# Who issues the loads of row blocks 9 to 15, and the order of work at the change of passes and at the end

## The edit

SP issues both halves of every first-pass load with a row block above 8; ScalarE skips them. ScalarE's issues of the second pass's first loads into the three plain buffers are put behind the last high part of the first pass, five units apart at least. Second-pass transposes stand 18 units ahead instead of 20. The store of the next-to-last row block (row block 7) is issued by SP, after a semaphore from GpSimd, instead of by GpSimd.

```diff
+SECOND_AHEAD = 18
...
+    last_high = max(u for u in hi_at if u < first_unit[NB])
+
+    sp_alone = [g for g in groups if not g.second and g.r > UPPER_TO]
     for g in groups[len(upper):]:
+        if g in sp_alone:
+            continue
         at = max(at + 5, free_at(g)) if taken_over(g) else max(at, free_at(g))
+        if g.second and place[g.n] < NBUF and not before[g.n].second:
+
+            at = max(at + 5, last_high + 1)
         loads_at.setdefault(at, []).append(g)
...
-        far = g.second or g.r <= UPPER_TO
+        far = g.r <= UPPER_TO
         for a, b in g.pieces:
-            at = max(at, g.first - (FAR_AHEAD if far else TURN_AHEAD) + a * len(g.cols))
+            ahead_by = SECOND_AHEAD if g.second else FAR_AHEAD if far else TURN_AHEAD
+            at = max(at, g.first - ahead_by + a * len(g.cols))
             turn_at.setdefault(at, []).append((g, a, b))
...
             for g in groups:
                 load_group(sp, g, 0)
+                if g in sp_alone:
+                    load_group(sp, g, 1)
+            r = jobs[-2][1]
+            sp.wait_ge(y_ready, 1)
+            for q in range(4):
+                sp.dma_start(out_rows[r // 2, r % 2, q], y[q * Q:(q + 1) * Q]).then_inc(last_stored, 16)
             store_last(sp, 0)
-            sp.wait_ge(last_stored, 64)
+            sp.wait_ge(last_stored, 128)
...
                 step(norm(g, step, y[:, :, :], inv_root))
+                if j == NJ - 2:
+
+                    pool.sem_inc(y_ready, 1)
+                    return
                 for q in range(4):
                     pool.dma_start(out_rows[r // 2, r % 2, q], y[q * Q:(q + 1) * Q]).then_inc(y_stored, 16)
```

More of the change, by code:

```diff
@@ L348, in build @@
         y_stored = sem("y_stored")
+        y_ready = sem("y_ready")
         pool_step = sem("pool_step")
```

## What the kernel has to compute

```python
def layer0(x, adj, w, W_agg):
    agg = relu((adj @ x) @ W_agg)
    s = sigmoid(w)[:, None]
    return s * agg + (1.0 - s) * x

def layer1(x, adj, weight):
    adj_norm = adj / sum(adj, axis=1, keepdims=True)
    return relu(adj_norm @ (x @ weight)) + 1e-4

x = layernorm(x + layer0(x, adj, w, W_agg))
x = layernorm(x + layer1(x, adj, weight))
```

## Where the time went without the edit

| | |
|---|---|
| median of 3 runs | 1646.76 us (1646.68 to 1650.91) |
| profiled execution, its time | 1648.38 us |
| profiled execution, its span | 1646.6 us |
| TensorE (PE) matmul busy | 1598.4 us (97%) |
| VectorE (DVE) busy | 1397.4 us (85%) |
| ScalarE (ACT) busy | 445.9 us (27%) |
| GpSimd (POOL) busy | 668.7 us (41%) |
| DMA | 436.54 MB, mean 265 GB/s |

### Profiler output for the unedited kernel

How to read it: one execution, slowest core, us unless ns; L and a number is a source line. 1 busy time by engine, 2 the same in 40 slices (tenths; PEclk the granted TensorE clock), 3 DMA queues, 4 the chain that set the end, 5 groups by cost and what they waited for, 6 DMA issues and landing times.

```text
span 1646.6 us, 16395 instructions
## 1 busy us (share of the span) xinstructions
PE 1598.4 (97%) x5610; PEld 1038.6 (63%) x5610; DVE 1397.4 (85%) x853; ACT 445.9 (27%) x551; POOL 668.7 (41%) x961
## 2 busy tenths in 40 slices
PE   6999999999999999999999999999899999999996
PEld 2344565766677777677777777887455555555553
DVE  5667898998899978988898989889598889989894
ACT  0000232332333333333333433342112112212221
POOL 4004745045062332505050505056317455755575
PEclk9999999999999999999999999999999999999998
DMA  9999999999899498888787777779999999999990
GB/s 300 326 328 348 307 294 288 265 273 262 237 255 266 126 243 201 238 214 243 204 218 207 203 205 209 180 186 252 304 345 348 328 340 351 347 351 349 347 295 20
DMA packets 450817, 436.54 MB, mean 265 GB/s; under 512 B 29296, under 2 KB 447984, under 8 KB 450736
## 3 DMA queue, kind: packets, MB, share of 16 engines
q1 hardware_dynamic: 222560, 212.00, 46.3%
q10 hardware_dynamic: 222992, 212.19, 44.4%
q0 software_dynamic: 5184, 11.31, 2.0%
HBM read 427.52 MB, written 7.86 MB: 264 GB/s over the span
## 4 chain that ended last, share of the span: by engine, by line
PE 81%; DVE 9%; DMA 5%; ACTq 3%; ACT 1%; issue 0%; SPq 0%; DVEq 0%
PE sums L488 80%; DMA a_full<-adj 4%; DVE a_full L623 3%; DVE a_lo L628 3%; ACTq L450 3%; PE fin L544 2%; DVE in_x_hi L623 1%; DMA in_z_lo<-adj 1%; DVE in_z_lo L623 1%; DVE x_hi L628 1%; ACT a_hi L561 0%; ACTq L455 0%; DVE z_hi L628 0%; DVE in_z_hi L623 0%; ACT act_out L590 0%
## 5 line engine op out<-in xcount | busy, mean ns | idle before, releaser
L623 DVE STREAM_TRANSPOSE a_full<-a_full 128x2048 f32<-128x2048 f32 (+1 forms) x262 | 589.1, 2257 | 81.2 <-DMA a_full<-adj 81.0
L488 PE MATMUL sums<-a_full,x_full 128*128 128x512 f32 x872 | 389.7, 595 | 17.6 <-DVE a_full L623 17.6
L561 ACT ACTIVATE a_hi<-a_full 128x1024 fp32r<-128x1024 f32 x194 | 200.9, 1054 | 469.0 <-PE sums L488 252.3
L628 DVE TENSOR_TENSOR a_lo<-a_full,a_hi 128x1024 fp32r<-128x1024 f32 x194 | 258.1, 1343 | 64.3 <-ACT a_hi L561 63.9
L488 PEld LDWEIGHTS sums<-a_full,x_full 128*128 128x128 f32 x872 | 165.1, 191 | 203.2 <-issue 191.3
L488 PE MATMUL sums<-a_lo,x_hi 128*128 128x512 f32 x532 | 214.0, 402 | 0.2 <-DVE a_lo L628 0.2
L784 POOL DMA_DIRECT2D partial<-part x14 | 9.2, 660 | 486.4 <-ACT part L576 485.8
L488 PE MATMUL sums<-a_lo,z_hi 128*128 128x512 f32 x476 | 191.5, 402 | 4.9 <-DVE a_lo L628 4.8
L488 PE MATMUL sums<-a_hi,z_lo 128*128 128x512 f32 x440 | 192.2, 437 | 0.0
L488 PE MATMUL sums<-a_hi,z_hi 128*128 128x512 f32 x440 | 173.1, 393 | 0.0
L488 PE MATMUL sums<-a_hi,x_lo 128*128 128x512 f32 x384 | 164.4, 428 | 4.4 <-ACT a_hi L561 4.4
(11 more groups left out here) (113 smaller groups left out, 2166.2 us busy)
## 6 DMA issues: line engine op xcount, KB each, us to landing
a_full<-adj SPq DMA_DIRECT2D x516, 256.0 KB, 7.7
a_full<-adj ACTq DMA_DIRECT2D x516, 256.0 KB, 8.5
in_z_hi<-adj SPq DMA_DIRECT2D x100, 256.0 KB, 9.9
in_z_hi<-adj ACTq DMA_DIRECT2D x100, 256.0 KB, 10.9
in_z_lo<-adj SPq DMA_DIRECT2D x96, 256.0 KB, 9.8
in_z_lo<-adj ACTq DMA_DIRECT2D x96, 256.0 KB, 10.8
in_x_hi<-adj SPq DMA_DIRECT2D x84, 256.0 KB, 11.2
in_x_hi<-adj ACTq DMA_DIRECT2D x84, 256.0 KB, 12.0
```

What stands on the lines that cost most here:

```text
L488: return nc.tensor.matmul(dst, left, right, start=start, stop=False, skip_group_check=True)
L561: nc.scalar.activation(high_of(pair), pair_of(room(unit.group), unit), ACT.Copy).then_inc(hi_done, 1)
L623: nc.vector.transpose(piece, piece).then_inc(turned, 1)
L628: nc.vector.tensor_tensor(pair_of(room(unit.group, low=True), unit), pair_of(room(unit.group), unit), high_of(pair).bitcast(F32), ALU.subtract
```

## A guess before measuring

The prediction took TensorE to bound the kernel where the change acts. Its terms summed as 1646.8 - 4 - 1.5 + 1.5 - 0.3, about 1642.5 us, range 1637 to 1651.

## On the chip

Run time went up by 2.8%.

The changed kernel took 1694.47 us (1692.35 to 1696.91, 4 runs) beside 1647.8 us before (1646.68 to 1650.91, 4 runs): a ratio of 1.0284, 95% interval 1.0272 to 1.0296, about 47 us slower. The profiled execution has a span of 1695.1 us.

A forecast was written before the change was run, and what follows sets the result against it.

The forecast's parts named there:

- The loads from one queue: Row blocks 9 to 15: second half leaves about 1.9 us later, TensorE mostly has slack; 1.5 us added.
- That TensorE, busy 98.92 of 100 us between 900 and 1000 us, left little to gain there: Row blocks 9 to 14: fewer load issues on ScalarE give back little more than the one missing microsecond.
- The hole at the change of passes: From 1100 to 1200 us TensorE is 8.4 us idle; the change removes one cause and eases another.
- The wait for the high part behind ScalarE's issues: Change of passes: 4.4 us wait for a high part made by ScalarE is removed, worth 4 us.
- the wait for low parts: Change of passes: 4.0 us wait on VectorE eased by second-pass transposes two units later, worth 1 to 2 us.
- The 5 to 6 us forecast: Change of passes: 4 us from the high-part wait plus 1 to 2 us from the low-part wait.
- The store at the end: Kernel end: moving the next-to-last block's store to SP lies off the path, worth 0 to 0.5 us.
- The strongest way to the other side: Seven blocks: later second half stalls transposes and TensorE once or twice each, about 1 us; 1655 us; slower had 0.18.
- the hole would be shifted and not closed: Change of passes, within the 1655 us slower case: the idle hole is only shifted, not closed.

The follow-up runs named there:

- without the load part: Against the kernel before, the whole change except that ScalarE still issues its halves of the loads in row blocks 9 to 15: 1645.36 us, ratio 0.9983.
- load part alone: Against the kernel before, only SP issuing both halves of all loads of row blocks 9 to 15, everything else as before: 1685.99 us, ratio 1.0238.

## Looking back

### Why the prediction was wrong

The prediction was 1642.5 us (1637 to 1651), the measured time is 1694.47 us beside 1647.8 us, and the direction was wrong too. Point by point:

**The loads from one queue: the step that failed.** The prediction counted 1.9 us more until the second half of a load leaves, said that TensorE mostly has slack for that except at a few group boundaries, and charged 1.5 us. Measured with the loads alone changed: 38.7 us of the 47. The slack is not there. With three buffers a load starts only when a buffer comes free, and the first transpose stands so close behind it that VectorE already waited for loads 39.1 us in this stretch before the change (92.9 us after). The main cause of the slowdown is that the first half of every tile in row blocks 9 to 15 is complete later: it needs transfers from both halves of the partitions, and SP, which issued first all of one half and then the other, has it complete only with its sixth transfer. At one change of row blocks the time from free buffer to first transpose went from 7.2 to 10.1 us. Two runs show that this is the main cause. With SP alone but the four transfers of the first half-tile issued first, the kernel took 1658.55 us: some 28 of the 38.7 us came back by order. With both queues kept and only the start of each load put off by two units of TensorE, it took 1686.6 us, although the two queues moved at full rate and rested in between. So late data alone is dear. That this total is close to the 1685.99 us of the loads from SP alone is in part chance: up to the end of row block 14 it lost 23 us against 34 us, and the rest in row block 15.

**That TensorE, busy 98.92 of 100 us between 900 and 1000 us, left little to gain there** stands, but TensorE was also said to have slack for a later load. A busy share near 100% says what an earlier load could give back; it says nothing of what a later one costs. The line that spoke to that was VectorE's repeated wait for loaded tiles, which the sum did not use.

**The hole at the change of passes.** The wait for the high part behind ScalarE's issues did go, as said (4.4 to 0.9 us without the load part), and the wait for low parts fell a little (4.0 to 3.2 us). The 5 to 6 us forecast were still not earned. The idle time moved from 1140 to 1180 us, where it fell by 5.4 us, to the 40 us behind, where it rose by 4.1 us. ScalarE now issues the second pass's first loads in one row behind the last high part of the first pass, and the next high part waits behind that row. On the chain that ended last, from the small product behind row block 15 to the one behind the next row block, ScalarE's load issues take 4.7 us before, 11.3 us without the load part, and 16.2 us with the whole change. So the wait came back behind the same kind of issues; no run put them elsewhere.

**The store at the end** was called worth 0 to 0.5 us. In the two profiles in which SP issues the next-to-last store, the end follows the last store's issue after 4.2 and 4.4 us; in the six in which GpSimd does, after 5.7 to 7.5 us. Without the load part the kernel is 0.9983 (0.9968 to 0.9997) of before. So the term was too small by some 1 to 3 us: the chain up to the last issue was read, not what comes behind it.

**The strongest way to the other side** named the right mechanism, transposes stalled by the later second half, at 1655 us. It was mis-sized by some 30 us: it priced one or two stalls of about 1 us in each row block, where the later first half-tile alone lengthened the way from free buffer to transpose by 2.9 us at one place, and loads stood on the chain that ended last 12 times instead of 5 between 560 and 1150 us. That the hole would be shifted and not closed came true.

**What stays open.** The whole change lost about 8 us more than its load part alone, although its other parts alone gain 2 us. The profiles, one of each kernel, show where, by the small product behind each row block. With both queues kept, the other parts shorten row block 15 by 9.7 us (84.8 us instead of 94.5 us) and lengthen the row block behind it by 6.4 us (60.8 us instead of 54.4 us). With SP alone they do not shorten row block 15 (94.4 us against 93.8 us with the load part alone), and they lengthen the one behind it by 8.8 us (62.7 us against 53.9 us). So what they cost is paid both times, and what they earn is gone when SP issues the loads. In both of these profiles with SP alone a load of the second pass on SP's queue, 14.7 and 14.8 us long, stands on the chain in row block 15, and none does in the kernel before; whether that is why was not tried. Also, 10 us of the load part remained when the pieces were put in order; whether by the lower rate of one queue or the later second piece was not told apart.

### What to carry to other kernels

Before taking a queue away from a load, count how many transfers must be issued before the first consumer can start, and order them by the consumer's pieces rather than by partition halves: the order alone was worth some 28 us here. A TensorE at 99% is no sign of slack upstream; look at how the engine before it gets its data, and if it already waits for loads between buffer and use, more latency in the load is paid again at many refills. A wait that is closed by reordering has to be followed one stretch further, since it may come back there.

### What the runs showed of the hardware

- Two queues that start together moved a load faster than one: most slices of 1 us at 240 to 350 GB/s side by side, and at 200 to 240 GB/s on SP's queue alone (363 in one in which a transfer of GpSimd's moved too), for the same 256 KB transfers. The Trainium skill, page "DMA: Bandwidth & Descriptors", section "Issuing engines are not separate DMA queues", says that all issuers' transfers run on the same 16 engines, and that issuing from several saves only issue time. By rate this trace does not agree: one queue filled 98.6% of the engines' time with 88.84 MB where two filled 77.7% with 93.4 MB in the same 458 us.
- In these runs the second queue gave that rate when both started together. Started 1.9 us behind, most slices of the sum stayed at 200 to 240 GB/s.
- Packets of 2 KB in place of 1 KB left the single queue at the same 198 GB/s from 672 to 1130 us.
- With the next-to-last store issued by SP instead of GpSimd, the span ended 4.2 and 4.4 us after the last store's issue in two profiles; with GpSimd's, 5.7 to 7.5 us in six. In the kernel before, GpSimd's four stores had landed by then (median 2.1 us after issue, issued from 1632.55 us); what takes the time is not shown.
